# Edge sums of a four-layer graph network: 40 weight columns in the prologue, cells of eight groups ahead of the next comparisons, sums ahead of key rows

**Trace summary.** The page is one execution under the profiler, slowest core; times in us unless marked ns, Lnnn a source line. Parts: engine busy times, 40 slices in busy tenths (PEclk is TensorE's granted clock), DMA queues, the critical chain, the costliest instruction groups (busy, mean ns, idle before and its releaser), DMA issues. The chain is left out here.

```text
span 2386.2 us, 40474 instructions
## 1 busy us (share of the span) xinstructions
PE 1319.5 (55%) x12270; PEld 731.6 (31%) x12270; DVE 1701.4 (71%) x4266; ACT 636.4 (27%) x1822; POOL 1563.1 (66%) x1191
## 2 busy tenths in 40 slices
PE   2333332333333332233323674499999979999997
PEld 2222222222222222222221231144344434333334
DVE  8999999999999999999980000133221359999995
ACT  0000000012231322313111112010000238888884
POOL 1788888888888888888887778400000138888884
PEclk6555555555555555555556787699999989999997
DMA  5666666646666666664468998899997956333331
GB/s 204 166 193 191 167 165 174 158 111 166 176 170 207 166 166 179 172 201 111 111 162 246 316 379 269 306 384 356 395 397 279 331 159 168 106 103 104 105 107 50
DMA packets 253762, 481.65 MB, mean 202 GB/s; under 512 B 130709, under 2 KB 140092, under 8 KB 243932
## 3 DMA queue, kind: packets, MB, share of 16 engines
q1 hardware_dynamic: 113180, 229.09, 28.1%
q10 hardware_dynamic: 26000, 245.78, 25.8%
q0 software_dynamic: 114480, 5.67, 12.4%
HBM read 312.54 MB, written 167.91 MB: 201 GB/s over the span
## 5 line engine op out<-in xcount | busy, mean ns | idle before, releaser
L1352 POOL DMA_INDIRECT table<-held x782 | 1215.4, 1554 | 307.8 <-issue 281.7
L773 DVE SCALAR_TENSOR_TENSOR resident<-banks,ring,resident 128x128 bf16<-128x128 f32 (+9 forms) x790 | 694.3, 947 | 0.3 <-DVE ring L759 0.3
L1138 PE MATMUL banks<-ident,held 128*128 128x128 f32 x790 | 189.2, 426 | 823.3 <-DVE held L785 822.2
L1138 PEld LDWEIGHTS banks<-ident,held 128*128 128x128 f32 x790 | 157.7, 225 | 830.7 <-DVE held L785 829.1
L1551 DVE TENSOR_TENSOR att<-att,banks_d 128x1024 f32<-128x1024 f32 (+1 forms) x350 | 365.0, 1085 | 36.5 <-POOL att L1616 27.7
L537 ACT ACTIVATE held<-held 128x128 f32<-128x128 f32 x575 | 171.8, 301 | 783.2 <-DMA weights_dram<-held 750.6
L1616 POOL TENSOR_SCALAR att<-att 128x1024 f32<-128x1024 f32 (+1 forms) x350 | 321.0, 936 | 84.2 <-ACT att L1519 84.1
L1290 PE MATMUL banks<-ring,scaled 128*64 128x512 f32 x1120 | 289.7, 613 | 135.3 <-DVE ring L947 54.6
L1519 ACT ACTIVATE att<-banks_d 128x1024 f32<-128x1024 f32 (+1 forms) x350 | 302.5, 915 | 78.7 <-PE banks_d L1639 78.6
L1404 POOL DMA_DIRECT2D parts_dram<-scaled x7 | 5.5, 781 | 380.4 <-DVE scaled L985 380.2
L1290 PEld LDWEIGHTS banks<-ring,scaled 128*64 128x64 f32 x1120 | 92.3, 140 | 298.2 <-issue 266.9
(11 more groups left out here) (227 smaller groups left out, 1417.1 us busy)
## 6 DMA issues: line engine op xcount, KB each, us to landing
table<-acc ACTq DMA_DIRECT2D x100, 800.0 KB
held<-table ACTq DMA_DIRECT2D x24, 3200.0 KB
ring<-weights_dram SPq DMA_DIRECT2D x60, 1280.0 KB, 13.1
ring<-counts_dram SPq DMA_DIRECT2D x54, 1280.0 KB, 12.4
weights_dram<-held ACTq DMA_DIRECT2D x25, 1600.0 KB
counts_dram<-c_tile ACTq DMA_DIRECT2D x24, 1600.0 KB, 5.5
count<-counts_dram SPq DMA_DIRECT2D x150, 256.0 KB, 2.7
table<-held POOLq DMA_INDIRECT x782, 3.1
```

The costliest lines, as they stand in the source:

```text
L773: ins = nc.vector.scalar_tensor_tensor(equal[b][:, OWN_AT[j]:OWN_AT[j + 1]], key_row[b][:, 0:(j + 1) * P], keys[:, bass.ds(g * G + j, 1)], ...
L1138: ins = nc.tensor.transpose(key_row[b][:, j * P:(j + 1) * P], keys_now[:, b, j:j + 1].to_broadcast([P, P]), k["ident"][:])
L1352: nc.gpsimd.indirect_dma_start(out=table, out_offset=bass.IndirectOffsetOnAxis(ap=cell[:, slot, j:j + 1], axis=0), in_=amount[:, slot, j, ...
```

**Starting point.**

| | us |
|---|---|
| median of three executions | 2391.72 |
| lowest, highest | 2390.16, 2396.36 |
| the profiled execution's own time | 2388.29 |
| its span | 2386.2 |
| busy: TensorE (PE), VectorE (DVE), ScalarE (ACT), GpSimd (POOL) | 1319.5, 1701.4, 636.4, 1563.1 |
| POOL L1352, 782 scatters, busy | 1215.4 |

**Task.**

```python
h = relu(layernorm(x)); x = x + L0(h, edge_index)   # three rounds of normalised sums over edges
h = relu(layernorm(x)); x = x + L1(h, edge_weight)  # segment_sum(h[src] * weight, dst) / deg, two linear maps
h = relu(layernorm(x)); x = x + L2(h, edge_index, edge_weight)  # Chebyshev sums of order 3, gates
h = relu(layernorm(x)); x = x + L3(h, src, dst)     # 4 heads, exp of clipped scores, sums per destination
```

**Patch.**

- VectorE copies the keys before it reduces the extremes, and splits only the first 40 of 790 weight columns before group 0; the other 750 are split after group 2 has its cells.
- The three steps that work out bounds (groups, tiles, needs) are put behind columns 0, 2 and 4 of the comparisons of group 0.
- Group 0's sums are issued on TensorE column by column, each behind its comparison; its key row is made before the bounds' small transposes.
- Groups 0 to 7 (before: 0 and 1) choose their cells before the next group's own comparisons; later groups choose them after.
- In every group TensorE adds up group g before it makes the key row of group g+2 (before: after it).

```diff
 KEPT_OUT = T - 2
 SLOTS = 18
+PROMPT = 8
 ROUNDS = (NG - 1) // SLOTS
 SMALL = 26
@@ -715,49 +717,68 @@
                 dve.wait_ge(edges_read, n)
 
             edges_of(dst_tile, totals, 1)
+            edges_of(keys, turned, 2)
+            nc.vector.tensor_copy(keys_now[:].rearrange("p b j -> p (b j)"), keys[:, 0:2 * G]).then_inc(first_keys, 1)
             of_groups = dst_tile[:].rearrange("p (g j) -> p g j", j=G)
             nc.vector.tensor_reduce(extremes[:, 0], of_groups, AX.X, ALU.max)
             nc.vector.tensor_reduce(extremes[:, 1], of_groups, AX.X, ALU.min).then_inc(extremes_ready, 1)
-            edges_of(keys, turned, 2)
-            nc.vector.tensor_copy(keys_now[:].rearrange("p b j -> p (b j)"), keys[:, 0:2 * G]).then_inc(first_keys, 1)
             edges_of(dst_row, totals, 3)
             dve.wait_ge(pool_step, 8)
             nc.vector.tensor_copy(masks[:, GE:GE + P], not_after[:]).then_inc(masks_set, 1)
             nc.vector.tensor_copy(row_numbers, rows_iota[:]).then_inc(masks_set, 1)
-
-            dve.wait_ge(extremes_turned, 1)
-            nc.vector.tensor_reduce(group_extremes[:, 0:1], turned[0:NG, 1, 0:P], AX.X, ALU.max)
-            link(nc.vector.tensor_reduce(group_extremes[:, 1:2], turned[0:NG, 1, P:2 * P], AX.X, ALU.min))
-            nc.vector.tensor_scalar(uses[:, 1], tiles_iota[0:NG, :], group_extremes[:, 0:1], group_less[0:NG, :],
-                                    ALU.is_le, ALU.mult)
-            nc.vector.tensor_scalar(uses[:, 0], tiles_iota[0:NG, :], group_extremes[:, 1:2], landed_count[0:NG, :],
-                                    ALU.is_ge, ALU.mult).then_inc(extremes_ready, 1)
+            nc.vector.tensor_copy(tile_numbers, tiles_iota[:]).then_inc(masks_set, 1)
             edges_of(w_e, totals, 4)
-            link(nc.vector.tensor_copy(parts[:, :, 0], w_e[:]))
-            link(nc.vector.tensor_tensor(w_e[:], w_e[:], parts[:, :, 0], ALU.subtract))
-            dve.wait_ge(extremes_turned, 2)
-            nc.vector.tensor_scalar(zeroed_need[:], turned[0:1, 1, 0:NG], 1.0, None, ALU.add).then_inc(needs_ready, 1)
-            nc.vector.tensor_reduce(tile_uses[:, 0:1], turned[0:T, 1, P:P + NG], AX.X, ALU.max)
-            nc.vector.tensor_reduce(tile_uses[:, 1:2], turned[0:T, 1, 2 * P:2 * P + NG], AX.X, ALU.min
-                                    ).then_inc(extremes_ready, 1)
-            link(nc.vector.tensor_copy(parts[:, :, 1], w_e[:]))
-            link(nc.vector.tensor_tensor(w_e[:], w_e[:], parts[:, :, 1], ALU.subtract))
-            nc.vector.tensor_scalar(schedule[:, 0], tiles_iota[0:1, :], float(LOAD_EVERY), float(LOADS_FROM),
-                                    ALU.mult, ALU.add)
-            nc.vector.tensor_scalar(schedule[:, 1], tiles_iota[0:1, :], float(1 - ZEROED_AHEAD), None, ALU.add)
-            link(nc.vector.memset(load_at[:, T:T + 1], float(NG)))
-            dve.wait_ge(extremes_turned, 3)
-            link(nc.vector.tensor_tensor(load_at[:, 0:T], turned[0:1, 1, 0:T], schedule[:, 0], ALU.max))
-            nc.vector.tensor_copy(load_need[:], load_at[:, 0:T]).then_inc(needs_ready, 1)
-            nc.vector.tensor_scalar(store_need[:], load_at[:, 1:T + 1], 1.0, float(NG), ALU.add, ALU.min
-                                    ).then_inc(needs_ready, 1)
-            nc.vector.scalar_tensor_tensor(zero_need[:], turned[0:1, 1, P:P + T], float(NG + 1), schedule[:, 1],
-                                           ALU.add, ALU.min).then_inc(needs_ready, 1)
-            nc.vector.tensor_copy(tile_numbers, tiles_iota[:]).then_inc(masks_set, 1)
-            nc.vector.tensor_copy(parts[:, :, 2], w_e[:])
-            nc.vector.memset(parts[:, 0:WHOLE_TILES, 3:4], 1.0)
-            link(nc.vector.tensor_scalar(parts[:, WHOLE_TILES, 3:4], partition[:], float(REST), None, ALU.is_lt))
+
+            def split_weights(first, end):
+
+                cols = slice(first, end)
+                for n in range(3):
+                    ins = nc.vector.tensor_copy(parts[:, cols, n], w_e[:, cols])
+                    if n < 2:
+                        link(ins)
+                        link(nc.vector.tensor_tensor(w_e[:, cols], w_e[:, cols], parts[:, cols, n], ALU.subtract))
+                if end < ECP:
+                    link(nc.vector.memset(parts[:, cols, 3:4], 1.0))
+                    return
+                nc.vector.memset(parts[:, first:WHOLE_TILES, 3:4], 1.0)
+                link(nc.vector.tensor_scalar(parts[:, WHOLE_TILES, 3:4], partition[:], float(REST), None, ALU.is_lt))
+
+            split_weights(0, 4 * G)
             dve.wait_ge(masks_set, 4)
+
+            def group_bounds():
+
+                dve.wait_ge(extremes_turned, 1)
+                nc.vector.tensor_reduce(group_extremes[:, 0:1], turned[0:NG, 1, 0:P], AX.X, ALU.max)
+                link(nc.vector.tensor_reduce(group_extremes[:, 1:2], turned[0:NG, 1, P:2 * P], AX.X, ALU.min))
+                nc.vector.tensor_scalar(uses[:, 1], tiles_iota[0:NG, :], group_extremes[:, 0:1], group_less[0:NG, :],
+                                        ALU.is_le, ALU.mult)
+                nc.vector.tensor_scalar(uses[:, 0], tiles_iota[0:NG, :], group_extremes[:, 1:2], landed_count[0:NG, :],
+                                        ALU.is_ge, ALU.mult).then_inc(extremes_ready, 1)
+
+            def tile_bounds():
+
+                dve.wait_ge(extremes_turned, 2)
+                nc.vector.tensor_scalar(zeroed_need[:], turned[0:1, 1, 0:NG], 1.0, None, ALU.add).then_inc(needs_ready, 1)
+                nc.vector.tensor_reduce(tile_uses[:, 0:1], turned[0:T, 1, P:P + NG], AX.X, ALU.max)
+                nc.vector.tensor_reduce(tile_uses[:, 1:2], turned[0:T, 1, 2 * P:2 * P + NG], AX.X, ALU.min
+                                        ).then_inc(extremes_ready, 1)
+                nc.vector.tensor_scalar(schedule[:, 0], tiles_iota[0:1, :], float(LOAD_EVERY), float(LOADS_FROM),
+                                        ALU.mult, ALU.add)
+                nc.vector.tensor_scalar(schedule[:, 1], tiles_iota[0:1, :], float(1 - ZEROED_AHEAD), None, ALU.add)
+                link(nc.vector.memset(load_at[:, T:T + 1], float(NG)))
+
+            def needs():
+
+                dve.wait_ge(extremes_turned, 3)
+                link(nc.vector.tensor_tensor(load_at[:, 0:T], turned[0:1, 1, 0:T], schedule[:, 0], ALU.max))
+                nc.vector.tensor_copy(load_need[:], load_at[:, 0:T]).then_inc(needs_ready, 1)
+                nc.vector.tensor_scalar(store_need[:], load_at[:, 1:T + 1], 1.0, float(NG), ALU.add, ALU.min
+                                        ).then_inc(needs_ready, 1)
+                nc.vector.scalar_tensor_tensor(zero_need[:], turned[0:1, 1, P:P + T], float(NG + 1), schedule[:, 1],
+                                               ALU.add, ALU.min).then_inc(needs_ready, 1)
+
+            prologue_steps = {0: group_bounds, 2: tile_bounds, 4: needs}
 
             def compare_tail(g, b):
 
@@ -767,18 +788,28 @@
                         keys[:, bass.ds(g * G - TAIL + i, 1)], masks[:, 0:(i + 1) * P], ALU.is_equal, ALU.mult, accum_out=next_tail[:, b, i:i + 1])
                 ins.then_inc(tail_compared, 1)
 
-            def compare_own(g, b, more=True):
-
+            def compare_own(g, b, more=True, first=False):
+
+                def copy_parts():
+                    return nc.vector.tensor_copy(parts_g[:, b], parts[:, bass.ds(g * G, G), :])
+
+                if first:
+                    copy_parts().then_inc(column_compared, 1)
                 for j in range(G):
                     ins = nc.vector.scalar_tensor_tensor(
                         equal[b][:, OWN_AT[j]:OWN_AT[j + 1]], key_row[b][:, 0:(j + 1) * P], keys[:, bass.ds(g * G + j, 1)],
                         masks[:, GE - j * P:GE + P], ALU.is_equal, ALU.mult, accum_out=earlier[:, b, j:j + 1])
+                    if first:
+                        ins.then_inc(column_compared, 1)
+                        if j in prologue_steps:
+                            prologue_steps[j]()
                 if more:
                     ins = nc.vector.tensor_copy(keys_now[:, b], keys[:, bass.ds((g + 2) * G, G)])
                 ins.then_inc(compared, 1)
                 dve.wait_ge(row_ready, g + 2 if more else NG)
                 edges = bass.ds(g * G, G)
-                nc.vector.tensor_copy(parts_g[:, b], parts[:, edges, :])
+                if not first:
+                    copy_parts()
                 nc.vector.tensor_tensor(keys_rel[:, b], keys[:, edges], dummy[:], ALU.subtract)
                 nc.vector.tensor_tensor(is_row[:, b], row_numbers.unsqueeze(1).to_broadcast([P, G, P]),
                                         dst_row[:, edges].unsqueeze(2).to_broadcast([P, G, P]), ALU.is_equal)
@@ -826,11 +857,21 @@
             dve.sem_inc(totals_free, 2)
             dve.sem_inc(slots_free, SLOTS)
             dve.wait_ge(row_ready, 1)
-            compare_own(0, 0)
-            dve.wait_ge(row_ready, 2)
-            compare_tail(1, 1)
```

(59 more changed lines are left out.)

**Forecast.** GpSimd's scattered adds to the table were taken to bound the first 1,530 us. A start about 10 us earlier and 5.7 us of a stop removed were put at 15.5 us, giving 2376.2 us, range 2370.5 to 2384.0.

**Effect.** Change in run time: -0.62%.

| | before | after |
|---|---|---|
| median of six executions, us | 2394.40 (2390.16 to 2397.23) | 2379.40 (2375.73 to 2381.30) |
| ratio, 95% interval | | 0.9938 (0.9926 to 0.9950) |
| the profiled execution, its span, us | 2388.29, 2386.2 | 2381.30, 2379.6 |

The change took 15.0 us off the median; the forecast was 15.5. So the end of these two profiles is read with care.

What follows compares the result with a forecast made beforehand.

Steps and rivals of the forecast that it cites:

- The strongest counter-argument: From 1300 us on the DMA queues, not GpSimd, hold the last tiles; time stays near 2390 us; chance of same 0.11.
- The early cells: Groups 1 to 7 choose cells before the next ten comparisons: cells every 15 us, against GpSimd's 18.6 us per group.
- the stop ahead of group 2: GpSimd's scatter stream stops 6.0 us ahead of group 2; the 5.7 us above the usual gap goes.
- The start: VectorE's prologue: first comparison 9.8 us earlier, bounds return 2.2, a 2.7 us wait goes; net about 10 us earlier.
- The step that failed: First comparison at 23.3 us: last edge copy begun at 20.95 (0.97 us), then a 40-column split of about 1.4 us.
- The other two terms: Group 0's comparisons: bounds return about 2.2 us; sums column by column remove the 2.72 us wait before the first totals.
- The split that was moved behind group 2: On VectorE, five operations of 1.2 to 1.5 us, some 8 us in all; group 3 still ready in time.
- The terms as forecast: Start 9.8 - 2.2 + 2.7, about 10 us earlier, and 5.7 us from the stop ahead of group 2; sum 15.5 us.

**Why the prediction was right, with two terms off.**

**What bounds the kernel.** The forecast was that GpSimd's stream of 782 scatters, 1.86 us apart, sets the end, and that whatever brings it forward brings the end forward. That is the cause of the measured 15.0 us: in the changed kernel the stream runs about 13 us ahead for most of its length, 8.8 us from an earlier first scatter (51.64 to 42.83 us) and 5.7 us from a stop that is gone, less about 2 us. Over seven profiles of six kernels the end came 860 to 864 us after the last scatter, though the last scatter itself lay between 1500.87 and 1526.20 us. The strongest counter-argument was that the DMA queues hold the last tiles whatever GpSimd does, so that the time stays near 2390 us. It failed: in four kernels that issue the same 782 scatters, only earlier, the stream's lead at scatter 301 of 782 (3.6 to 13.3 us) lay inside the interval of the time saved each time. Leaving out ten late scatters brought the time from 2377.6 to 2365.5 us, though that also took their transfers off the queues. The queues have a part in it only: stops of the stream, most of them on scatters that had not landed, summed to 16 to 23 us in the last 280 us, and took back some of the 18.6 us that the ten scatters would have filled.

**The early cells.** The forecast was that groups 1 to 7 would have their cells every 15 us, faster than GpSimd's 18.6 us per group, and that the stop ahead of group 2 would go. Measured: cells of groups 0, 1 and 2 at 40.67, 55.78 and 70.88 us, 15.1 us apart, and no stop. The early cells pay in full only with both changes of order, on VectorE and on TensorE. With the early cells but TensorE's key rows put ahead of the sums again, each total came some 2.5 us later, stops of 2.0 and 4.7 us stood ahead of groups 3 and 8, and the kernel took 2387.3 us (ratio to the kernel before 0.9973). With the old prologue but both orders changed it took 2380.7 us (ratio 0.9953), and the stream ran 8.7 us ahead. With the short prologue alone the first scatter came 9.2 us earlier, but stops of 5.8 and 3.8 us stood ahead of groups 2 and 3, 3.6 us of lead were left, and the kernel took 2387.5 us (ratio 0.9982). So most of the gain belongs to the groups. The short prologue is worth some 4 us of lead with them or without: the 8.7 and 3.6 us add up to 12.3, and the whole change has 12.9 to 13.3.

**The start was over-sized.** The first comparison was forecast at 23.3 us and came at 25.08. The step that failed took the last edge copy at its old time, 20.95 us; it came at 22.31, after a wait of 1.36 us for TensorE's turn of the weights. This view of TensorE by stretches (columns: sum, PE busy, PEld busy, DVE, ACT, POOL, granted clock, DMA share, GB/s) shows the turn in the kernel before and, in the second fence, after the change:

```profile
19.80:20.75 0.95, 0.95 (x7) 0.72 (x7) 0.91 (x5) 0.00 (x0) 0.00 (x0) 1.00 0.61 233
```

```profile
20.55:22.28 1.73, 1.73 (x8) 1.73 (x9) 0.40 (x3) 0.00 (x0) 0.00 (x0) 0.50 1.03 417
```

The turn began 0.75 us later. Of this, 0.20 us stand in the profile from TensorE's first transpose on; the rest came with the copy of the keys, which now stands ahead of the extremes and itself waits 0.58 us for TensorE. The turn then ran at a granted clock of 0.50 (1.2 GHz) instead of 1.00 (2.4 GHz): seven transposes took 1.73 us instead of 0.95. So the order costs some 0.6 us of the 1.36, and the clock the rest. With the same prologue but the key rows put ahead of the sums again, the turn ran at full clock, the last copy waited 0.59 us and the first comparison came at 24.17 us:

```profile
20.40:21.36 0.96, 0.96 (x9) 0.96 (x10) 0.41 (x3) 0.00 (x0) 0.00 (x0) 1.00 1.04 430
```

The new prologue ran in five profiles. In three of them TensorE had been idle for 2.40 to 2.43 us shortly before, and the turn ran at 0.50; in two it had been idle for 1.71 and 1.72 us, and the turn ran at 1.00 and 0.81. In the two profiles with the old prologue the idle time was 0.87 and 0.92 us, and the clock 1.00. The 40-column split with its first copy took 1.8 us up to the first comparison, where 1.4 was forecast. The other two terms held: from the first comparison to the first totals it took 14.59 us, against 15.37 with the wait of 2.72 us in them, so the bounds cost 1.9 us there where 2.2 were forecast. The first scatter came 8.8 us earlier instead of 10.

**One cost was not in the sum.** The split that was moved behind group 2 was held to be free, as group 3 would be ready in time. It was (cells at 95.17 us, first scatter at 100.83 us), but the split's casts and subtractions on VectorE lengthened the scatters that GpSimd issued beside them: 1.94 to 2.40 us instead of 1.55, 2.0 and 2.5 us in two profiles of the changed kernel. With the split kept in the prologue, ahead of the first scatter, no scatter there was lengthened. A cast is enough for it: with the short prologue alone, a scatter that began beside the last cast, with no other split step left, took 2.32 us:

```profile
89.50 1.42 DVE L736 CAST ring<-ring 128x750 bf16<-128x750 f32 x1
89.67 2.32 POOL L1395 DMA_INDIRECT table<-held  x1 [0.30 <-issue]
```

That a scatter grew by 0.4 to 0.9 us, less than one cast of 1.41 us, does not rule out that it was held until the cast ended, as none of these scatters began together with a cast. The Trainium skill, on its page "SBUF — State Buffer", section "Who interferes with whom", says that VectorE's casts can, where their operands allow it, enter a mode in which they contend with GpSimd for a shared pair of ports, and that whichever comes second then blocks until the other ends. The trace fits this at the ends: eleven of the thirteen long scatters beside the split, over five profiles, ended 0.08 to 0.13 us after a cast ended, the other two 1.07 us after. Which mode the casts ran in, no run shows.

It does not take a cast, nor this change. Nine scatters in the seven profiles, far from any split, began 0.4 to 1.3 us ahead of the end of a normalisation step of VectorE that reads two f32 inputs (128x1600). They took 1.82 to 2.75 us, and each ended 1.42 to 1.43 us after that step. One of them is in the kernel before:

```profile
907.82 1.83 DVE L877 SCALAR_TENSOR_TENSOR h<-h,stat 128x1600 f32<-128x1600 f32 x1
...
909.08 2.00 POOL L1352 DMA_INDIRECT table<-held  x1 [0.30 <-issue]
```

**How the sum came out.** 8.8 + 5.7 - 2.0 gives 12.5 us where 15.5 were forecast; the stream's own short stops made it 13.3 us at 600 us. The terms as forecast make 16.0 us when added up exactly (9.8 - 2.2 + 2.7 + 5.7), 15.7 with the start rounded to 10; 15.5 was put down. The measured 15.0 us, with an interval of 12.0 to 17.7, does not tell 12.5 from 15.5, so that 15.0 came so near to 15.5 is luck in part. What the last 280 us of the stream add or take back was not settled to better than a few us, as two profiles of the same kernel differ by 4.8 us in the stops there.

**What to carry to other kernels.**

When one engine's queue is the bottleneck over many rounds, the profit of a change elsewhere is the shift of that queue, start and every stop together; follow one and the same instruction number through both traces instead of comparing totals. An earlier start counts only as far as no later stop takes it back (9.2 us of it left 3.6 us here, with the moved work in the producer's way), so the first few rounds may want another order (short latency) than the rest (high throughput). Work moved out of a prologue to a place beside the bottleneck engine isn't free even if that engine never waits for it: look at the duration of its instructions there, not only at its gaps.

**What the runs showed of the hardware.**

- An indirect DMA issued by GpSimd (128 rows) took 1.55 us, and 1.94 to 2.40 us beside casts and two-input subtractions of 128x750 f32 on VectorE. In three kernels with the split at three different places the long scatters moved along with it (82.1, 87.2 and 88.7 us), and with the split in the prologue there were none in these groups.
- A VectorE step with two f32 inputs lengthens such a DMA without any cast: nine of them that began inside a 128x1600 step of this kind took 1.82 to 2.75 us and ended 1.42 to 1.43 us after it. Three that began within 0.02 us of such a step's start kept their 1.55 us, and the step took 1.88 us instead of 1.82 or 1.83. None of the 53 that began inside the groups' 128x1280 products, which read one of their two inputs from PSUM (`banks`), was lengthened in the kernel before.
- Seven 128x128 f32 transposes took 0.95 us at a granted clock of 1.00 and 1.73 us at 0.50. The clock was 0.50 in the three profiles where TensorE had been idle for 2.40 to 2.43 us shortly before, and 1.00 in three and 0.81 in one where it had been idle for 0.87 to 1.72 us.
